# GpSimd's gathers in an edge loop: waiting for the group two places back

## The chip, the cores and the metric

The kernel runs on one core of one Trainium2 chip. Its time is what one execution takes on the device, in microseconds (us); lower is better. Three executions were timed and one more was profiled.

## The reference, cut to what matters

The reference applies four residual blocks to a graph of 8192 nodes with 128 features. The change lies in the second, a mixture of four experts whose gates come from graph attention over 524,288 random edges:

```python
h = (x_flat @ W_gat).reshape(M, HEADS, NUM_EXPERTS)
a_src = (h * att_src).sum(-1)
a_dst = (h * att_dst).sum(-1)
e = leaky_relu(a_src[src] + a_dst[dst], 0.2)
ee = exp(e - segment_max(e, dst)[dst])
alpha = ee / (segment_sum(ee, dst)[dst] + 1e-16)
agg = segment_sum(h[src] * alpha[:, :, None], dst) + b_gat
scores = layernorm(agg).reshape(M, HEADS, NUM_EXPERTS).mean(1)
...                                   # top 2 of 4 experts, softmax of the two: g
hh = gelu(x @ W1[ei] + b1[ei])
out = out + g[..., None] * (hh @ W2[ei] + b2[ei])
```

## The kernel before, in words

The edges were sorted into records earlier: `rec` holds, for each slot, the destination's place within its partition block and the number of the source row. The function `edge_gates` walks through them. Its stage "edges" is one loop over *rounds*, five in this execution, and each round has four *chunks* (`RG = 4`). A chunk is 16 columns (`CK = 16`) of 128 edges, one edge for each partition. Each chunk number g of a round has buffers of its own: `RC[g]` (the records, loaded by SyncE, line 1113), `GT[g]` (the gathered rows of the table `tab`, 24 floats each) and `OH[g]` (the one-hots of the destinations).

What one chunk does:

- GpSimd (the queue POOL) waits for `gt_read` (VectorE has read this GT buffer's last content, line 1263) and for `rc_in[g]` (the records are there), and then issues 16 gathers, line 1165. Each is an indirect DMA of 128 rows into one column of `GT[g]`.
- TensorE transposes the one-hots (line 1434), ScalarE copies them out of PSUM (line 1354, `OHT`), TensorE looks up the destinations' logits with them (line 1442), and VectorE adds up the result (lines 1243 to 1247).
- VectorE waits for the chunk's 16 gathers (line 1250), computes the logits z (lines 1252 to 1255) and the next chunk's one-hots (line 1184), ScalarE takes the exponential (line 1359), VectorE forms the weighted messages `VP` (lines 1262 to 1268), TensorE scatters them by one-hot matmuls (line 1452), and VectorE sums (lines 1193, 1194) and issues comparisons that count repeated edges (lines 924, 925; TensorE counts them in line 1459).

In the first four rounds (`LEAD = 4`, 16 chunks, the *leading* rounds) the experts' feed-forward of 512 nodes is woven into each chunk, on TensorE and ScalarE: for each of the four experts two hidden matmuls (line 1412) into `HP`, two GELUs (line 1365) that empty it, output matmuls (lines 1420 and 1423), one copy (line 1372) and one store. TensorE's order in a chunk is written out by hand: hidden 0, look-up, hidden 1, output 0, hidden 2, half of the counts, output 1, the other half, hidden 3, output 2, scatter, output 3. ScalarE's is: GELUs 0, the copies `OHT`, GELUs 1, copy of output 0, exponential, GELUs 2, copy 1, GELUs 3, copies 2 and 3. The exponential and the GELU need different tables, so each exponential has a table load ahead of it and another behind it. In the last round (4 chunks, the *late* round) there are no experts, and VectorE makes three sets of count comparisons in a chunk instead of one.

The gathers are paced (`PACE = 4`). The semaphore `gt_in[g]` rises by 16 for each gather that has landed. Ahead of gathers 4, 8 and 12 of a chunk GpSimd waits until all gathers of the same chunk issued so far have landed (line 1163). Ahead of the first gather of a chunk there is no such wait. After each wait stands a `sem_inc` on a semaphore that nothing waits for.

Of the kernel before, what the change touches and what calls it, by code (L numbers as in the profile page):

```python
# [946 lines left out]
def edge_gates(nc, ident, rec, tab, tab_out, rows, ctl, repeat, classes, b_gat, ln_gamma, ln_beta, G, XT, W1, b1, W2, b2, y, YB, y_in):  # L947
# [12 lines left out]
    CK = 16  # L960
    RG = T // CK
# [11 lines left out]
    PACE = 4  # L973
# [3 lines left out]
    with Phase(nc, "gat") as ph:  # L977
# [9 lines left out]
        RC = [ph.sbuf(f"RC{k}", [P, CK, 2], I32) for k in range(RG)]  # L987
        rc_in = [ph.sem(f"rc_in{k}") for k in range(RG)]
        with Phase(nc, "pre") as pp:
# [7 lines left out]
            with nc.Block() as block:  # L997
                @block.sync
                def _(sp):
                    sp.dma_start(RC[0][:], rv[:, 0:CK, :]).then_inc(rc_in[0], 16)  # L1000
# [37 lines left out]
        with Phase(nc, "edges") as pr:  # L1038
# [48 lines left out]
            dve_step, node_ok, node_exp, passed, counted, last_in, id_ok = pr.sems(  # L1087
                "dve_step", "node_ok", "node_exp", "passed", "counted", "last_in", "id_ok")
            w_in, b2_clear, b2_in, b2_ok, h_ok, hid_ok, y_ok, y_used = pr.sems(
                "w_in", "b2_clear", "b2_in", "b2_ok", "h_ok", "hid_ok", "y_ok", "y_used")  # L1090
            y_out = [pr.sem(f"y_out{e}") for e in range(NE)]
            gt_in = [pr.sem(f"gt_in{k}") for k in range(RG)]
            START, IN_CHUNK, AHEAD, AMID, AT_END = 11, 21, 10, 1, 16
            far = 1 << 21

            def rounds_of(eng):
                return eng.value_load(ctl[0:1, 1:2], min_val=LEAD + 1, max_val=MOST)

            def levels_of(eng):
                return eng.value_load(levels[0:1, 0:1], min_val=1, max_val=MOST_LEVELS)  # L1100

            def begin(eng, l):
                eng.wait_ge(level_ok, l + 1)
                eng.sem_inc(passed, 1)
                return eng.value_load(offs[0:1, 0:1], min_val=0, max_val=far)

            with nc.Block() as block:
# [36 lines left out]
                @block.gpsimd  # L1144
                def _(pool):
                    nc.gpsimd.iota(node_no[:], pattern=[[1, P]], base=0, channel_multiplier=0,  # L1146
                                   allow_small_or_imprecise_dtypes=True).then_inc(counted, 1)
                    nc.gpsimd.iota(value, pattern=[[1, P], [0, GC]], base=0, channel_multiplier=0,
                                   allow_small_or_imprecise_dtypes=True).then_inc(value_ok, 1)
                    pool.wait_ge(tab_out, 16)  # L1150
                    rounds = rounds_of(pool)
                    n = levels_of(pool)
                    with pool.Fori(0, n) as l:
                        off = begin(pool, l)
                        with pool.Fori(0, rounds) as r:
                            for g in range(RG):
                                pool.wait_ge(gt_read, (off + r) * RG + g + 1)
                                pool.sem_inc(passed, 1)
                                pool.wait_ge(rc_in[g], (off + r) * 16 + 16)
                                pool.sem_inc(passed, 1)  # L1160
                                for c in range(CK):
                                    if c and c % PACE == 0:
                                        pool.wait_ge(gt_in[g], (off + r) * (16 * CK) + 16 * c)
                                        pool.sem_inc(passed, 1)
                                    pool.indirect_dma_start(GT[g][:, c, :], None, tab,  # L1165
                                                            bass.IndirectOffsetOnAxis(ap=RC[g][:, c, 1:2], axis=0)).then_inc(gt_in[g], 16)

                @block.vector
                def _(dve):
# [12 lines left out]
                    def one_hots(g):  # L1182
                        now(nc.vector.tensor_copy(df[:], RC[g][:, :, 0]))
                        now(nc.vector.tensor_tensor(OH[g][:], node_no[:].unsqueeze(1).to_broadcast([P, CK, P]),
                                                    df[:].unsqueeze(2).to_broadcast([P, CK, P]), ALU.is_equal))
                        dve.sem_inc(oh_ok, 1)

                    def gather_sums(g, seen):
                        dve.wait_ge(sc_ok, seen)
                        dve.sem_inc(passed, 1)  # L1190
                        for h in range(2):
                            o = g * CK + h * HK
                            now(nc.vector.tensor_reduce(red[h][:], OUT[h][:, 0:HK * 3 * VW].rearrange("p (c k v) -> p c v k", c=HK, k=3), AX.X, ALU.add))
                            now(nc.vector.tensor_tensor(acc[:, o:o + HK, :], acc[:, o:o + HK, :], red[h][:], ALU.add))
                        dve.sem_inc(acc_ok, 1)
# [16 lines left out]
                    def heads(x):  # L1212
                        return x.rearrange("p c (h e) -> p c h e", h=NH)

                    def over(x):
                        return x.unsqueeze(3).to_broadcast([P, x.shape[1], NH, NE])

                    def among(x, n):
                        return x.unsqueeze(1).to_broadcast([P, n, x.shape[1]])
# [13 lines left out]
                    def late_hots(g, r):  # L1233
                        for i in range(g * IN_LATE, (g + 1) * IN_LATE):
                            dve.wait_ge(late_used, (off + r) * LATE_SETS + i + 1)
                            dve.sem_inc(passed, 1)
                            count_hots((1 + i) % 2, EARLY_SETS + i, late_hot)

                    def chunk(r, g, l, leading):
                        k = (off + r) * RG + g  # L1240
                        dve.wait_ge(lk_ok, k + 2)
                        dve.sem_inc(passed, 1)
                        now(nc.vector.tensor_reduce(adv[:], LK[:, 0:CK * 3 * NH].rearrange("p (c k h) -> p c h k", c=CK, k=3), AX.X, ALU.add))
                        dve.sem_inc(lk_read, 1)
                        now(nc.vector.tensor_tensor(lim[:], adv[:], among(ext[:, 0:NH], CK), ALU.add))
                        now(nc.vector.scalar_tensor_tensor(out=most[:], in0=lim[:], scalar=0.2, in1=lim[:], op0=ALU.mult, op1=ALU.max))
                        now(nc.vector.tensor_scalar(most[:], most[:], shift[:], None, ALU.subtract))
                        if not leading:
                            late_hots(g, r)
                        dve.wait_ge(gt_in[g], (off + r) * (16 * CK) + 16 * CK)  # L1250
                        dve.sem_inc(passed, 1)
                        now(nc.vector.tensor_tensor(lg[:], GT[g][:, :, HE:HE + NH], adv[:], ALU.add))
                        now(nc.vector.scalar_tensor_tensor(out=z[:], in0=lg[:], scalar=0.2, in1=lg[:], op0=ALU.mult, op1=ALU.max))
                        now(nc.vector.tensor_tensor(z[:], z[:], most[:], ALU.subtract))
                        now(nc.vector.tensor_scalar(z[:], z[:], LEVEL, None, ALU.min))
                        dve.sem_inc(z_ok, 1)
                        dve.wait_ge(rc_in[(g + 1) % RG], (off + r) * 16 + (16 if g + 1 < RG else 32))
                        dve.sem_inc(passed, 1)
                        one_hots((g + 1) % RG)
                        dve.wait_ge(w_ok, k + 1)  # L1260
                        dve.sem_inc(passed, 1)
                        now(nc.vector.tensor_tensor(heads(val[:, :, NH:VW]), heads(GT[g][:, :, 0:HE]), over(val[:, :, 0:NH]), ALU.mult))
                        dve.sem_inc(gt_read, 1)
                        now(nc.vector.tensor_copy(VP[:, :, 0, :], val[:]))
                        now(nc.vector.tensor_tensor(rem[:], val[:], VP[:, :, 0, :], ALU.subtract))
                        now(nc.vector.tensor_copy(VP[:, :, 1, :], rem[:]))
                        now(nc.vector.tensor_tensor(rem[:], rem[:], VP[:, :, 1, :], ALU.subtract))
                        now(nc.vector.tensor_copy(VP[:, :, 2, :], rem[:]))
                        dve.sem_inc(vp_ok, 1)
                        gather_sums(g, k + 1)  # L1270
                        if leading:
                            add_counts(same_used, l * EARLY_SETS + r * RG + g + 1)
                            count_hots((g + 1) % 2, r * RG + g + 1, same_hot)
                        else:
                            add_counts(late_used, (off + r) * LATE_SETS + (g + 1) * IN_LATE + 2)
# [4 lines left out]
                    with dve.Fori(0, n) as l:  # L1280
                        off = begin(dve, l)
# [288 lines left out]
class LoopSteps:  # L1570
# [10 lines left out]
    def now(self, ins):  # L1581

        self.eng.wait_ge(self.sem, self(ins))
# [1412 lines left out]
```

## Time and profile before

| | |
|---|---|
| median of three timed executions | 3402.65 us (3397.93 to 3403.32) |
| the profiled execution's own time | 3400.26 us |
| its span, first to last instruction | 3398.6 us |
| mean granted TensorE clock over the span | 0.905 |
| edges stage, about | 1720 to 2318 us of the span |
| its 16 leading chunks, line 1252 of the first to that of the 16th | 1751.24 to 2165.02 us |
| TensorE / VectorE / ScalarE / GpSimd busy in 1751 to 2165 | 354.6 / 193.1 / 185.4 / 254.1 of 414 us |

How to read it: the share of busy time is an average. An engine that is busy half of the time can still set the pace if the others wait for it, and the granted clock, a share of the full 2.4 GHz, tells how fast TensorE was allowed to run in a stretch: 0.5 is the lower level, 1.2 GHz, and a value between is a mixture of the two over that stretch.

### The profile page before, as it was taken

The numbers are of one execution on the slowest core, as the hardware profiler recorded it, in microseconds if no ns is written. First come the engines' busy times: TensorE is split into PE (matmuls) and PEld (weight loads), VectorE is DVE, ScalarE is ACT, GpSimd is POOL, SyncE is SP. The second block draws the span as 40 slices with busy tenths as digits, with TensorE's granted clock in tenths as the row PEclk, the third lists the DMA queues.
The fourth block names the chain that finished last, engine by engine and source line by source line (L and its number), as shares of the span: only waits on it lengthen the run. The fifth ranks groups of instructions, "written<-read, shape, count | busy, mean of one in ns | idle before, by whom it ended". The sixth has DMA issues, their size and how long they took to land. (4 is left out here: it accounts for less than half of the span.)

```text
span 3398.6 us, 54152 instructions
## 1 busy us (share of the span) xinstructions
PE 2498.4 (74%) x16350; PEld 1670.6 (49%) x16350; DVE 2272.1 (67%) x4140; ACT 1368.7 (40%) x2278; POOL 1103.7 (32%) x1035
## 2 busy tenths in 40 slices
PE   0342122699999999999458888751579999959993
PEld 0342122444444444444436666551568888836662
DVE  9999899778878788787654444478844444423333
ACT  6220100478878788786524444300421111112221
POOL 0000200677777500000046666650002222224442
PEclk9999999899999999999569899755589999979997
DMA  5999799455645445452131111115335555434446
GB/s 174 364 358 410 307 393 379 158 175 178 216 157 205 175 170 209 165 207 91 50 50 46 47 48 48 35 7 188 113 122 160 157 160 160 128 104 129 126 124 200
DMA packets 233818, 568.58 MB, mean 167 GB/s; under 512 B 52113, under 2 KB 93944, under 8 KB 225134
## 3 DMA queue, kind: packets, MB, share of 16 engines
q1 hardware_dynamic: 146006, 376.34, 32.3%
q10 hardware_dynamic: 56152, 163.80, 13.0%
q0 software_dynamic: 31552, 27.13, 3.6%
q8 instruction: 51, 0.84, 0.1%
q14 instruction: 57, 0.47, 0.0%
HBM read 443.12 MB, written 125.87 MB: 167 GB/s over the span
## 5 line engine op out<-in xcount | busy, mean ns | idle before, releaser
L1885 PE MATMUL at_out<-at_pt,top_H 128*128 128x512 f32 x2048 | 930.8, 601 | 29.8 <-ACT at_agg L1737 29.8
L1727 ACT ACTIVATE at_rl<-at_qrow,at_less,at_steep 128x512 f32<-128x512 f32 x1024 | 742.9, 803 | 81.4 <-DVE at_pt L1813 56.7
L1813 DVE SCALAR_TENSOR_TENSOR at_pt<-at_rl,at_turned 128x1024 f32<-128x1024 f32 x512 | 626.6, 1224 | 155.0 <-PE at_out L1885 84.7
L1885 PEld LDWEIGHTS at_out<-at_pt,top_H 128*128 128x128 f32 x2048 | 372.7, 190 | 433.2 <-issue 390.4
L2104 PE MATMUL at_out<-at_parts,at_a 128*128 128x258 f16 x4096 | 461.0, 273 | 11.4 <-ACT at_parts L2133 11.4
L2104 PEld LDWEIGHTS at_out<-at_parts,at_a 128*128 128x128 fp8e4 x4096 | 399.4, 98 | 65.0 <-issue 11.5
L907 POOL DMA_INDIRECT rec<-at_part x304 | 395.0, 1299 | 106.6 <-issue 89.5
L1165 POOL DMA_INDIRECT edges_GT<-tab,gat_RC x320 | 341.4, 1067 | 226.5 <-DMA edges_GT<-tab,gat_RC 144.6
L2052 POOL DMA_INDIRECT slots<-at_Y,at_dest x128 | 122.8, 960 | 398.4 <-DVEq L2278 362.3
L652 PE MATMUL pack_bp<-top_weights,sort_recs 128*128 128x8 bf16 x1696 | 76.0, 170 | 233.7 <-DMA sort_recs<-in_adj_dram 233.7
L2550 PE MATMUL ex_hp<-ex_XS,ex_WB 128*128 128x512 f32 (+1 forms) x472 | 218.3, 599 | 2.0 <-DMA ex_WB<-wts 2.0
L2656 POOL DMA_INDIRECT y<-ex_YS,ex_to x156 | 153.3, 983 | 201.0 <-DVE ex_YS L2637 161.2
L2616 DVE TENSOR_TENSOR ex_HH<-ex_SU,ex_hp 128x512 f32<-128x512 f32 (+1 forms) x118 | 81.0, 686 | 164.0 <-ACT ex_SU L2594 164.0
L652 PEld LDWEIGHTS pack_bp<-top_weights,sort_recs 128*128 128x128 fp8e4 x1696 | 61.9, 106 | 249.0 <-DMA sort_recs<-in_adj_dram 143.0
L1412 PE MATMUL edges_hp<-top_H,edges_up 128*128 x256 | 155.4, 740 | 39.2 <-ACT f_YB L1365 22.0
L1146 POOL IOTA edges_node_no<- 128x128 f32 x1 | 0.2, 238 | 551.0 <-POOLq L67 551.0
L2594 ACT ACTIVATE ex_SU<-ex_hp 128x512 f32<-128x512 f32 (+1 forms) x118 | 70.3, 595 | 236.3 <-PE ex_hp L2550 236.3
L1804 DVE TENSOR_SCALAR at_turned<-at_packed 128x512 uint16<-128x512 uint16 x520 | 148.7, 287 | 0.0
L1423 PEld LDWEIGHTS edges_yp<-edges_down,f_YB 128*128 128x128 f32 x1024 | 132.0, 201 | 19.0 <-issue 16.4
L1459 PE MATMUL edges_lk<-f_YB 128*128 128x64 bf16 x928 | 119.2, 301 | 28.5 <-DVE f_YB L925 28.5
L861 PE MATMUL bucket_bp<-top_weights,bucket_raw 128*128 128x8 bf16 x960 | 43.9, 170 | 127.2 <-DMA bucket_raw<-in_adj_dram 127.2
L397 POOL DMA_DIRECT2D packed_adj<-sort_recs x18 | 13.5, 752 | 370.1 <-ACT sort_recs L560 370.1
(550 smaller groups left out, 3577.4 us busy)
## 6 DMA issues: line engine op xcount, KB each, us to landing
sort_recs<-in_adj_dram SPq DMA_DIRECT2D x212, 512.0 KB, 8.9
at_adj<-in_adj_dram SPq DMA_DIRECT2D x192, 512.0 KB, 7.3
adjT<-at_turned ACTq DMA_DIRECT2D x64, 1024.0 KB, 5.0
at_a<-adjT SPq DMA_DIRECT2D x128, 512.0 KB, 3.5
bucket_raw<-in_adj_dram ACTq DMA_DIRECT2D x120, 512.0 KB, 10.2
ex_WB<-wts SPq DMA_DIRECT2D x42, 533.0 KB, 3.6
y<-f_YB ACTq DMA_DIRECT2D x64, 256.0 KB, 2.4
f_YB<-y SPq DMA_DIRECT2D x16, 1024.0 KB, 10.5
```

The lines of the kernel that those rows point to most:

```text
L652: ins = nc.tensor.matmul(BP[:, u % 2, o:o + WORDS // 4], raw_bits[s % NR][:, k * P:(k + 1) * P, 0], weights[:], start=True, stop=True)
L907: pool.indirect_dma_start(rec, bass.IndirectOffsetOnAxis(ap=part[h][:, c, 2:3], axis=0), part[h][:, c, 0:2], None, bounds_check=LAST, oob_ ...
L1165: pool.indirect_dma_start(GT[g][:, c, :], None, tab, bass.IndirectOffsetOnAxis(ap=RC[g][:, c, 1:2], axis=0)).then_inc(gt_in[g], 16)
L1412: nc.tensor.matmul(HP[:, k, :], up[:, e, k * P:(k + 1) * P], XT[:, bass.ds(slab[0] * GQ, GQ), :], start=True, stop=True).then_inc(h_ok, 1)
L1423: ins = nc.tensor.matmul(YP[:, q * D:(q + 1) * D], HH[e % 2][k][:, q * P:(q + 1) * P], down[:, e, k, :], start=False, stop=(q == GQ - 1 an ...
L1727: ins = nc.scalar.activation(RL[v % NBUF][:, k, :], qrow[:], ACT.Relu, bias=less[:], scale=steep[:, u:u + 1])
L1804: ins = nc.vector.tensor_scalar(planes[m % 2][:, :, :, b, :], PK[:, m * JP:(m + 1) * JP, :].rearrange("p j (t w) -> p j t w", t=RT), b, 0x ...
L1813: nc.vector.scalar_tensor_tensor(out=PT[v % NBUF][:], in0=RL[v % NBUF][:], scalar=1.0, in1=AT[v // VP % 2][:, 2 * (v % VP):2 * (v % VP) + ...
L1885: ins = nc.tensor.matmul(OUT[:], H[:, u, :], PT[v % NBUF][:, k, :], start=(u == 0), stop=(u == T - 1))
L2104: ins = nc.tensor.matmul(OUT[:, g, x, 0:2 * D1], ones[c % NBUF][:, j, x * P:(x + 1) * P], parts[:, u].rearrange("p k d -> p (k d)"), start ...
L2550: ins = nc.tensor.matmul(HP[0:n, k, s, :], WB[b][:, w:w + n], XS[b][:], start=True, stop=True)
L2656: pool.indirect_dma_start(y, bass.IndirectOffsetOnAxis(ap=to[b][:, q:q + 1], axis=0), YS[b][:, q, :], None, bounds_check=2 * N - 1, oob_is ...
```

## The change

The semaphore of a chunk's gathers is split in two: groups of four gathers with an even number (0 and 2) raise `gt_in[g][0]`, those with an odd number `gt_in[g][1]`, each by 64 for a group. Ahead of a group GpSimd waits for the group two places back. For groups 2 and 3 that is group 0 or 1 of the same chunk; for groups 0 and 1 it is group 2 or 3 of the chunk before. For the first chunk of a round, the wait for group 2 of the fourth chunk stands at the end of the round before, and there is none for group 3. A chunk thus has four waits and not three, apart from the first chunk of a round, which has two and the one at the round's end. VectorE waits for both semaphores of a chunk. The gathers themselves are the same.

```diff
-            gt_in = [pr.sem(f"gt_in{k}") for k in range(RG)]
+            gt_in = [[pr.sem(f"gt_in{k}_{j}") for j in range(2)] for k in range(RG)]
...
                                 for c in range(CK):
-                                    if c and c % PACE == 0:
-                                        pool.wait_ge(gt_in[g], (off + r) * (16 * CK) + 16 * c)
+                                    j = c // PACE
+                                    if c % PACE == 0 and j < 2 and g:
+                                        pool.wait_ge(gt_in[g - 1][j], (off + r) * (8 * CK) + 8 * CK)
+                                        pool.sem_inc(passed, 1)
+                                    if c % PACE == 0 and j >= 2:
+                                        pool.wait_ge(gt_in[g][j - 2], (off + r) * (8 * CK) + 4 * CK)
                                         pool.sem_inc(passed, 1)
                                     pool.indirect_dma_start(GT[g][:, c, :], None, tab,
-                                                            bass.IndirectOffsetOnAxis(ap=RC[g][:, c, 1:2], axis=0)).then_inc(gt_in[g], 16)
+                                                            bass.IndirectOffsetOnAxis(ap=RC[g][:, c, 1:2], axis=0)).then_inc(gt_in[g][j % 2], 16)
+                            pool.wait_ge(gt_in[RG - 1][0], (off + r) * (8 * CK) + 8 * CK)
+                            pool.sem_inc(passed, 1)
...
-                        dve.wait_ge(gt_in[g], (off + r) * (16 * CK) + 16 * CK)
-                        dve.sem_inc(passed, 1)
+                        for j in range(2):
+                            dve.wait_ge(gt_in[g][j], (off + r) * (8 * CK) + 8 * CK)
+                            dve.sem_inc(passed, 1)
```

## Rows read from the trace of the kernel before

**Rows 1.** The page's list of groups: busy, mean ns | idle before, releaser

```profile
L907 POOL DMA_INDIRECT rec<-at_part x304 | 395.0, 1299 | 106.6 <-issue 89.5
L1165 POOL DMA_INDIRECT edges_GT<-tab,gat_RC x320 | 341.4, 1067 | 226.5 <-DMA edges_GT<-tab,gat_RC 144.6
```

**Rows 2.** Waits, 1720 to 2300 us: us in total, times, longest us

```profile
POOL edges_GT L1165 <- DMA edges_GT<-tab,gat_RC: 144.6, 60, 3.3
DVE edges_lg L1252 <- DMA edges_GT<-tab,gat_RC: 121.5, 16, 9.4
...
PE edges_hp L1412 <- ACT f_YB L1365: 22.0, 11, 4.0
```

**Rows 3.** Timeline of GpSimd, around the start of a chunk at 2026.03: start, us

```profile
2021.01 0.95 POOL L1165 DMA_INDIRECT edges_GT<-tab,gat_RC  x1 [2.16 <-DMA edges_GT<-tab,gat_RC]
...
2026.03 0.95 POOL L1165 DMA_INDIRECT edges_GT<-tab,gat_RC  x1 [0.30 <-issue]
...
2034.11 0.95 POOL L1165 DMA_INDIRECT edges_GT<-tab,gat_RC  x1 [2.17 <-DMA edges_GT<-tab,gat_RC]
```

**Rows 4.** Busy us of each engine in the 15 leading laps, sum and mean

```profile
sum 413.78, PE 354.40 PEld 263.89 DVE 193.14 ACT 185.41 POOL 254.03; mean PE 23.63 PEld 17.59 DVE 12.88 ACT 12.36 POOL 16.94
```

**Rows 5.** Waits of TensorE, 1751 to 2165 us

```profile
PE edges_lk L1442 <- ACT edges_OHT L1354: 33.8, 30, 3.0
PE edges_hp L1412 <- ACT f_YB L1365: 18.3, 10, 4.0
PE edges_yp L1420 <- ACT f_YB L1372: 7.2, 15, 0.5
```

**Rows 6.** Timeline of TensorE: two stalled chunks, last hidden matmul to scatter

```profile
2005.17 3.75 PE L1412 MATMUL edges_hp<-top_H,edges_up 128*128 x4 [1.80 <-ACT f_YB L1365]
...
2011.70 0.62 PE L1452 MATMUL edges_out<-edges_VP,edges_OH 128*128 128x60 bf16 x16
...
2059.91 1.96 PE L1412 MATMUL edges_hp<-top_H,edges_up 128*128 x4 [1.59 <-ACT f_YB L1365]
...
2063.70 0.62 PE L1452 MATMUL edges_out<-edges_VP,edges_OH 128*128 128x60 bf16 x16
```

**Rows 7.** Timeline of TensorE: hidden matmuls 1 and 2 behind two look-ups

```profile
1991.83 1.96 PE L1412 MATMUL edges_hp<-top_H,edges_up 128*128 x4
...
1995.62 1.88 PE L1412 MATMUL edges_hp<-top_H,edges_up 128*128 x4
...
2073.69 3.75 PE L1412 MATMUL edges_hp<-top_H,edges_up 128*128 x4
...
2080.10 1.88 PE L1412 MATMUL edges_hp<-top_H,edges_up 128*128 x4
```

**Rows 8.** The instructions of line 1165

```profile
DMA to landing us min/median/max: 2.3/2.6/5.0
```

**Rows 9.** Timeline of VectorE: the first chunk's gathers are awaited

```profile
1751.24 0.23 DVE L1252 TENSOR_TENSOR edges_lg<-edges_GT,edges_adv 128x64 f32<-128x64 f32 x1 [9.43 <-DMA edges_GT<-tab,gat_RC]
```

**Rows 10.** Timeline of ScalarE and TensorE in the chunk of 2050

```profile
2050.57 1.88 PE L1412 MATMUL edges_hp<-top_H,edges_up 128*128 x4
2051.00 0.58 ACT L1372 COPY f_YB<-edges_yp 128x512 f32<-128x512 f32 x1 [1.46 <-PE edges_yp L1423]
...
2056.23 2.09 PE L1459 MATMUL edges_lk<-f_YB 128*128 128x64 bf16 x16
```

**Rows 11.** A late lap: busy us of PE, PEld, DVE, ACT, POOL; clock, DMA, GB/s

```profile
2207.60:2236.51 28.91, 15.55 (x144) 14.58 (x144) 20.52 (x46) 2.19 (x3) 16.50 (x16) 0.50 0.13 8
```

**Rows 12.** Timeline: a gather beside line 1184, one beside line 925

```profile
2001.81 2.29 DVE L1184 TENSOR_TENSOR edges_OH<-edges_node_no,edges_df 128x2048 bf16<-128x2048 f32 x1
...
2002.82 2.10 POOL L1165 DMA_INDIRECT edges_GT<-tab,gat_RC  x1 [0.30 <-issue]
...
2017.88 0.97 POOL L1165 DMA_INDIRECT edges_GT<-tab,gat_RC  x1 [0.30 <-issue]
2017.94 0.69 DVE L925 TENSOR_TENSOR f_YB<-f_YB 128x1024 bf16<-128x1024 bf16 x1
```

## The prediction

> **What bounds the kernel now.** I read the page first: its list of groups gives line 1165, the gather, 226.5 us of idle time ahead of it, 144.6 us of that behind its own transfers [rows 1]. That is a count of idle time on an engine that may not matter, so next I asked who waits for whom in the edges stage [rows 2]. Two of its rows belong together: GpSimd waits 60 times for gathers (three paced waits in each of 20 chunks, 2.4 us each), and VectorE waits 16 times, 121.5 us in all, for the same gathers. There are 20 chunks, 16 in the leading rounds and 4 in the last round, so every leading chunk has its VectorE waiting for the gathers and no late chunk has.
>
> Next, how GpSimd spends a chunk [rows 3]. A gather takes 0.95 us and the next starts 0.30 us after it, so 1.255 us each; at a paced wait the gap is 2.16 us instead of 0.30. The first gather of a chunk follows with 0.30 us too, although two waits and two increments stand ahead of it: a wait that is already met costs nothing that can be seen.
>
> Now the lap of the loop. Between the first and the sixteenth arrival at line 1252 there are 15 laps of 27.59 us (413.78 / 15) [rows 4], and GpSimd's own lap is the same: 16.94 us busy, 16 gaps of 0.30 (4.9), and three waits that add some 1.95 each (5.8) make 27.6. GpSimd therefore sets the pace of the leading rounds.
>
> But is anything close behind? This decides the size. In the same 15 laps TensorE is busy 354.40 us and waits 33.8 us for the turned one-hots, 18.3 us for the hidden units of ScalarE and 7.2 us for its copies [rows 4, 5]; together 413.7, the whole time. So TensorE has only one wait that gathers can cause: the 18.3 us ahead of the matmul of line 1412. How: the late gathers make z late, ScalarE stands at the exponential's table load of line 1359 and behind it stand the two GELUs that must empty HP before the last expert's matmul. Over all 16 leading chunks it is 22.0 us in 11 chunks [rows 2]. The VectorE wait of 7.6 us per lap is mostly slack, not gain.
>
> TensorE's own time holds a second part. After such a stall the matmuls often run at the lower of the two clock levels: from the stalled matmul of line 1412 to the scatter of line 1452 it took 6.53 us in one chunk (2005.17 to 2011.70) and 3.79 us in another (2059.91 to 2063.70) [rows 6]. In the 16 chunks the excess over 3.79 is 2.71, 2.12, 1.69, 1.49, 2.90, 2.74 and 2.34 us in seven chunks that stalled there, nothing in the other four that stalled and nothing in the five that didn't: 16.0 us. The same drop comes behind the look-up, which the change does not touch: from the matmul of line 1412 after it to the next one takes 3.79 us at full clock (1991.83 to 1995.62) and up to 6.41 (2073.69 to 2080.10) [rows 7]; 12 of 15 laps show it, 20.2 us in all, 1.35 a lap.
>
> **The change part by part.** *GpSimd's waits.* Sixty waits for groups just issued become waits for the group two back. Its last gather was issued one whole group, some 5.0 us (4 x 1.255) plus its own 1.25 earlier, and gathers land 2.3 to 5.0 us after issue, 2.6 in the median [rows 8], so each wait should be met on arrival and cost 0, as at a chunk's start today. GpSimd's free lap is 16.94 + 16 x 0.305 = 21.8 us. The first chunk's gathers end 3 x (2.41 - 0.30) = 6.3 us sooner, at 1744.9 instead of 1751.2; VectorE has stood there since 1741.8 (1751.24 less its wait of 9.43) [rows 9], so up to 3 us of that one wait stay, inside the slack.
>
> *What is next.* TensorE's lap without its gather stalls: (413.8 - 18.3 - 13.65 of lower clock) / 15 = 25.5 us (13.65 is the 16.0 less the sixteenth chunk's 2.34). It exceeds 21.8, so GpSimd gains 3.7 us of room every lap, runs ahead to the four buffers and then stands at gt_read, which harms nobody. ScalarE: with z early, table loads and exponential (1.28 + 0.26 + 1.28) start when the first output copy ends, 2051.6 in one chunk, and the GELUs (1.26) end at 2055.7; TensorE, whose third hidden matmul started at 2050.57, reaches the next at 2058.3 [rows 10]. VectorE is 12.9 of 27.6 us busy. SyncE reloads a buffer's indices when its chunk has been read, which is also what lets GpSimd refill it.
>
> *Queues moved past.* The gathers move earlier on GpSimd's queue alone, and nothing else is queued there in this stage. Eight gathers in a row, the last four of a chunk and the first four of the next, already run today at 0.95 us each and end with a 2.17 us wait like the others [rows 3], so eight in flight build up no backlog. More than that, steadily, this trace doesn't show for gathers; the nearest rows are the scatters of line 907, eight issued ahead of a wait, 1.30 us mean in a stage with far more transfers [rows 1]. Even (1.30 + 0.30) x 16 = 25.6 is only TensorE's lap. I take 1.06 and keep 1.30 for the range.
>
> *Added.* Four more semaphores, one more wait and increment per chunk on VectorE, one more at a round's end on GpSimd: met when reached, so 0; at most 0.05 us x 4 in the late round, where VectorE is on the path.
>
> *The late round.* Line 1252 waits for no gather there (16 waits in 20 chunks) [rows 2]; a lap is 28.9 us, VectorE busy 20.5 of it [rows 11]. It starts earlier by the whole gain and stays as it is: 0.
>
> *Sum.* 22.0 + 16.0 = 38.0 us. Behind the stage a barrier holds all engines, and nothing there can take it back. The profiled execution took 3400.26 us (span 3398.6), so 3362.3; the median of the runs is 3402.65, 2.4 higher, and I place the forecast on it, at **3365**. Bounds of the terms: the 22.0 is waiting and goes if the gathers are early. The 16.0 goes fully if clock drops follow the stalls, and not at all if they only move. The look-up's 20.2 may vanish, or grow from 1.35 to the dearest seen, 2.62 a lap (+19).
>
> **The rivals.** (a) *GpSimd is held by VectorE and stays the bound.* One gather in most chunks takes 2.10 us instead of 0.95, and it overlaps the one-hot comparison of line 1184, 2.29 us long; yet a gather beside line 925 took 0.97 [rows 12]. If free-running gathers stood still during all comparisons of a lap, 2.29 + 4 x (0.42 + 0.69) = 6.7 us, GpSimd's lap would be 20.1 + 6.7 = 26.8: 6.3 + 15 x (27.6 - 26.8) = 18 us gained, 3384. The Trainium skill (SBUF — State Buffer, SBUF: two separate sides) states this as a rule: while VectorE runs an instruction that takes both ports, GpSimd is locked out of the shared pair and cannot write the descriptors of its DMAs. By that rule the time would be the 3384, and the trace bears it out for one comparison per chunk and not for the four pairs. Chance 0.08.
> (b) *The clock recovers everywhere.* With no stall the drops behind the look-up vanish as well: another 20 us, 3345. For it: three of 15 look-ups ran at full clock. Against it: two of the five look-ups that followed a chunk without a stall or a drop in its second half ran full, three did not. Chance 0.12.
> (c) *The waits aren't met*: with more gathers in flight they land over 6.3 us after issue, and GpSimd keeps its lap: no change, 3403. The longest landing today is 5.0. Chance 0.04.
> (d) *Slower: the clock.* TensorE's clock drops in both places of every lap, behind the look-up (2.62) and at the last hidden matmul (2.90): 5.5 us a lap. The gain of 38.0 counts on 1.35, so it decides from 1.35 + 38.0 / 15 = 3.9 us a lap on; at 5.5 it gives 15 x 5.5 - 20.2 - 38.0 = +24 us, 3427. For it: the late round runs at 0.50 of full speed, the 1.2 GHz level [rows 11]; against it: there TensorE is busy 15.55 of 28.91 us, 54%, here it would be 89% ((354.4 - 13.65) / 381.8). Chance 0.04.
>
> **How the numbers follow.** Main case 0.72, its own range 3350 to 3378: it holds half of the lower-clock term either way. With (a) at 3384 and (b) at 3345 the range is 3343 to 3387; the tails of the three cases, (c) and (d) stay out of it. A measurement of this kernel tells 0.2%, 6.8 us, from no change. Faster: main, (a) and (b), 0.92; within: (c), 0.04; slower: (d), 0.04.
>
> **What would show it.** The three waits per chunk on line 1165 gone, gathers every 1.25 us until gt_read holds them; line 1252 waiting in at most the first chunk; TensorE's wait of line 1412 on ScalarE near 0; leading laps of 25.5 us with VectorE now waiting for lines 1452 and 1442; late laps unchanged at 28.9. I am wrong if the gather itself grows to 1.3 us or more, if the 1412-to-1452 stretch stays over 3.79 without a stall ahead of it, or if the look-up's drops change by more than 1 us a lap.

## The result and the profile after

| | before | changed |
|---|---|---|
| median | 3402.27 us (3397.93 to 3403.32, 4 runs) | 3349.71 us (3348.95 to 3352.20, 4 runs) |
| ratio | 1 | 0.9853, 95% interval [0.9839, 0.9866]; by the two medians alone 0.9846 |
| the profiled execution | 3400.26 us | 3352.20 us |
| span | 3398.6 us | 3350.6 us |
| line 1252, now 1259: first to 16th arrival | 413.78 us | 369.06 us |

The change makes the kernel 1.5% faster, 52.6 us by the medians and 48.1 us by the two profiled executions. Lines behind the edit have moved by 4 to 7: the gather is line 1169 now, z 1259, the hidden matmul 1419, its GELU 1372, the look-up 1449, the scatter 1459.

First, who waits for whom in the edges stage of the changed kernel (us in total, times, longest), against [rows 2] and [rows 5]:

```profile
PE edges_lk L1449 <- ACT edges_OHT L1361: 43.8, 40, 4.2
...
POOL edges_GT L1169 <- DMA edges_GT<-tab,gat_RC: 11.3, 37, 0.3
...
PE edges_yp L1427 <- ACT f_YB L1379: 7.7, 16, 0.5
...
DVE edges_lg L1259 <- DMA edges_GT<-tab,gat_RC: 2.4, 1, 2.4
```

GpSimd's waits fell from 144.6 us to 11.3, and these are 37 times the 0.30 us that lie between any two gathers. VectorE waits for gathers once, 2.4 us, in the first chunk. TensorE's 22.0 us ahead of the hidden matmul are gone from the list, and nothing has taken their place there.

Second, the gathers themselves: lengths in ns (min/median/max), and time to landing. Shortest and median are as they were; the longest landing is 5.4 us and not 5.0 [rows 8]:

```profile
L1169 POOL DMA_INDIRECT edges_GT<-tab,gat_RC x320: 947/952/3028, 1722.4 to 2160.2; - x160
...
DMA to landing us min/median/max: 2.3/2.6/5.4
```

From the second chunk's first gather (1744.45) to the last chunk's (2140.40) there are 18 laps of 22.0 us. The last gather starts at 2160.2, 124 us earlier than before (2284.6).

Third, busy time in the 15 leading laps, against [rows 4]:

```profile
core 0: us, PE busy (x) PEld busy (x) DVE busy (x) ACT busy (x) POOL busy (x), PEclk, DMA share, GB/s
1745.64:2114.70 369.06, 327.97 (x2460) 252.49 (x2460) 194.93 (x436) 187.37 (x258) 287.31 (x269) 0.97 0.25 53
```

A lap is 24.60 us (369.06 / 15). TensorE does the same 15 laps of work in 328.0 instead of 354.4 us, because its granted clock is 0.97 instead of 0.91. It and its own waits (33.9 for the one-hots, 7.2 for the copies) fill the whole time, so TensorE is the bound now.

Fourth, the stretches of TensorE that tell the clock, against [rows 6, 7]. Two neighbouring look-ups, each from the hidden matmul behind it to the next:

```profile
1965.44 1.96 PE L1419 MATMUL edges_hp<-top_H,edges_up 128*128 x4
...
1969.24 1.88 PE L1419 MATMUL edges_hp<-top_H,edges_up 128*128 x4
...
1988.93 3.52 PE L1419 MATMUL edges_hp<-top_H,edges_up 128*128 x4
...
1994.29 1.88 PE L1419 MATMUL edges_hp<-top_H,edges_up 128*128 x4
```

3.80 us and then 5.36. In the 15 laps of this execution the drop comes behind every second look-up, 7 times (1.57, 1.69, 1.49, 1.69, 1.57, 1.68 and 1.64 us, 11.3 in all) where the kernel before had 12 (20.2 us). The stretch from the last hidden matmul to the scatter is 3.73 or 3.74 us in all 16 chunks.

From TensorE's first hidden matmul of the stage to the scatter of the 16th chunk it took 447.05 us before and takes 397.49 now. The 49.6 us are 22.0 of waiting, 16.0 of lower clock behind it, 8.9 of lower clock behind the look-ups, and 2.7 of small differences (a stalled chunk's gap is 0.17 us longer than its recorded wait, for one). The stage began 1.6 us later than before (first hidden matmul at 1730.51 against 1728.94), so the span is 48.0 us shorter. The late round is unchanged: its three laps took 86.44 us and take 86.38.

### The profile page after: what moved, and what is told of

Its sections match the earlier page's. It is cut to its first block and busy times, and to the rows that moved or that the text cites. A ratio compares the mean times of both kernels' runs of the same rounds, so it can differ in the third digit from the quotient of the medians.

```text
span 3350.6 us, 54182 instructions
## 1 busy us (share of the span) xinstructions
PE 2471.1 (74%) x16350; PEld 1660.4 (50%) x16350; DVE 2274.1 (68%) x4140; ACT 1371.2 (41%) x2278; POOL 1106.0 (33%) x1035
## 5 line engine op out<-in xcount | busy, mean ns | idle before, releaser
L1419 PE MATMUL edges_hp<-top_H,edges_up 128*128 x256 | 135.3, 655 | 17.2 <-issue 17.2
```

The costliest lines, as they stand in the source:

```text
L1419: nc.tensor.matmul(HP[:, k, :], up[:, e, k * P:(k + 1) * P], XT[:, bass.ds(slab[0] * GQ, GQ), :], start=True, stop=True).then_inc(h_ok, 1)
```

## The experiments

All times are medians; the kernel before is timed beside each group of runs, on the same chip. It took 3394.6, 3394.5 and 3395.2 us there, about 7 us less than on the first chip, so kernels are compared with the one beside them.

**Fewer, more and no paced waits.** Only the constant of the kernel before is changed; at 16 no wait is left.

```diff
-    PACE = 4
+    PACE = 8        # e1;  2 in e2, 16 in e3
```

> The kernel before with one paced wait per chunk (after eight gathers) instead of three. Theory A (the gathers' lap sets the pace of the leading rounds until it falls below TensorE's): GpSimd's lap becomes 22.0 + 1.95 = 23.9 us, still below TensorE's 24.6, so the time is that of the changed kernel, 3350 within 5 us. Rival B (each wait removed is worth a share of the gain): two of three waits are gone, so two thirds of 52 us, 3367.

> The kernel before with seven paced waits per chunk, one for every two gathers. Theory A: GpSimd's lap becomes 27.6 + 4 x 1.95 = 35.4 us; the 16 leading chunks cost 16 x 7.8 = 125 us more, and the four late chunks, whose lap of 28.9 us now lies below GpSimd's, some 25 us more: about 3550. Rival B (waits off the path): 3402.

> The kernel before with no paced wait at all; VectorE still waits for all 16 gathers of a chunk. Up to a whole chunk and more may be in flight. Theory A: no wait of the changed kernel costs anything, so the same time, 3350 within 4 us, gathers of 1.07 us mean, landing in 2.6 us. Rival C (pacing protects the queue): gathers of 1.3 us or more or landings above 5 us, and 3360 or more.

One wait: 3351.9 us, ratio 0.9874 [0.9857, 0.9890]. No wait: 3351.0, 0.9875 [0.9858, 0.9891]. Seven waits: 3599.5, 1.0606 [1.0587, 1.0625]. The changed kernel took 3350.3 and 3351.1 beside the same kernel before (below). So taking away two of three waits gives all of the gain, not two thirds, and the third gives nothing that can be told: rival B is out. C is out as well: 3351.0 us is below its 3360, and the median gather of the kernel without waits takes the same 0.952 us (its trace gives no landing times):

```profile
L1165 POOL DMA_INDIRECT edges_GT<-tab,gat_RC x320: 947/952/2926, 1720.9 to 2158.4; - x160
```

The kernel with one wait sits on the edge. Its wait is 3.1 us each (62.5 / 20) and its leading lap 24.88 us, which GpSimd fills (17.31 us busy, a gap of 3.00, 15 of 0.30) and TensorE too. VectorE still waits a little for gathers. TensorE lost something by it once in the profiled execution, 2.26 us of waiting ahead of a last hidden matmul and 2.6 us of lower clock behind it; that execution took 3358.7 us, the slowest of the four:

```profile
POOL edges_GT L1165 <- DMA edges_GT<-tab,gat_RC: 62.5, 20, 5.1
...
DVE edges_lg L1252 <- DMA edges_GT<-tab,gat_RC: 39.0, 16, 7.5
```

With seven waits theory A expected 3550 and the time was 49 us above that. The sign and the mechanism hold, the price of a wait didn't: I had taken 1.95 us each, as with three waits. With seven a gap is 389.0 / 140 = 2.78 us over the stage, and 280.7 / 105 = 2.67 in the 15 leading laps, where it was 100.3 / 45 = 2.23 with three waits; with one it was 3.00. The leading lap is 37.47 us (562.10 / 15), and GpSimd fills it: 16.0 us busy, seven gaps of 2.67 (18.7) and nine of 0.30 (2.8).

```profile
POOL edges_GT L1165 <- DMA edges_GT<-tab,gat_RC: 389.0, 140, 5.4
```

The late laps become 45.1, 45.0 and 40.1 us instead of 28.9, longer than the gaps alone make them. In the late round, where VectorE issues its count comparisons in long runs, two gathers stood still beside such a run, for 4.56 and 5.91 us instead of 0.95. The longer one ended 0.82 us behind the last comparison of the run (2437.00 against 2436.18):

```profile
2431.09 5.91 POOL L1165 DMA_INDIRECT edges_GT<-tab,gat_RC  x1 [3.06 <-DMA edges_GT<-tab,gat_RC]
...
2435.49 0.69 DVE L925 TENSOR_TENSOR f_YB<-f_YB 128x1024 bf16<-128x1024 bf16 x1
```

**The exponential later.** This asks whether ScalarE's stand is the cause or only the place where late gathers show. The kernel before, with

```diff
                                     leave(l, q, u + e - 1, e - 1)
-                                    if e == 1:
+                                    if e == 2:
                                         weights_of(k)
```

> The kernel before, all three waits kept, with ScalarE's exponential put behind the copy of output 1 instead of output 0, so that a late z no longer holds up the GELUs of the third expert. Theory A: TensorE's 22 us of waiting at the hidden matmul go, but the lap stays that of the gathers, 27.6 us, and the waiting turns up elsewhere: 3402 within 7 us. Rival D (the path runs through ScalarE's stand at the table load, and the gathers have slack of their own): most of the gain comes without any change of the gathers, 3365 or less.

3395.9 us against 3394.6, ratio 1.0005 [0.9995, 1.0014]. TensorE's waits in 1751 to 2165 us:

```profile
PE edges_out L1452 <- DVEq L1269: 35.0, 15, 3.4
PE edges_lk L1442 <- ACT edges_OHT L1354: 30.9, 30, 3.0
```

The wait at line 1412 is gone and 35.0 us have appeared at the scatter, which now stands for the messages of the late gathers. The gathers set the lap, and the wait goes wherever the first consumer stands. Rival D falls.

**Filling the look-up's wait.** The gain that the forecast lacked came mostly from the clock behind the look-ups, 8.9 us. To see what a drop hangs on, I put TensorE work with no use into that wait of the changed kernel. It changes no result.

```diff
                             ins.then_inc(turned, 1)
                         pe.wait_ge(lk_read, k + 1)
                         pe.sem_inc(passed, 1)
+                        for f in range(12):            # 24 in e7
+                            nc.tensor.matmul(LK[:, 256:384], OH[g][:, f % CK, :], identB[:], start=True, stop=True)
```

> The changed kernel, unaltered, on the chip of the next two runs, so that they can be compared with it. Theory A: 1.3 to 1.5% below the kernel before; TensorE's clock drops behind 7 or 8 of 15 look-ups.

> The changed kernel with 12 extra matmuls of 128x128 columns (bf16, into a part of the look-up's PSUM bank that nobody reads) between the transposes and the look-up matmuls, where TensorE otherwise waits 1.34 us for ScalarE's copy. They leave the order and all waits as they are; the output is the same. Theory E (the lower clock behind a look-up comes from the thin work and the wait there): fewer than 3 of the 12 look-ups that wait 1.34 us drop, those with 2.95 us of wait still do, 5 to 7 us less than the changed kernel. Rival F (the drops come at their own times): the same count of drops, and the time within 3 us of the changed kernel.

> The same with 24 extra matmuls, about 1.5 us at full clock, which fills the wait of 1.34 us and half of the 2.95 us one. Theory E: no drop or one behind the 12 short waits and fewer behind the three long ones, 8 to 11 us less than the changed kernel, less 15 x 0.2 us that the filling overruns the wait. Rival F: the overrun only, up to 5 us more than the changed kernel.

The changed kernel took 3350.3 us here, with 12 extra matmuls 3345.2 and with 24 3342.0 (ratios to the kernel before 0.9869 [0.9853, 0.9886], 0.9853 [0.9836, 0.9869] and 0.9842 [0.9825, 0.9858]). The runs with 12 all lie below those without; between 12 and 24 the single runs overlap. With either filling all 12 look-ups of the leading laps that used to wait 1.34 us (1.34 to 1.40) ran at full clock: no drop, where 4 of these 12 dropped without filling. The three at the start of a round, where ScalarE loads a table first, still dropped, with 24 as well, against what theory E expected there; with 12 extra matmuls like this:

```profile
1936.90 0.34 PE L1451 MATMUL edges_lk<-gat_near,edges_OHT 128*128 128x12 bf16 x8 [2.30 <-ACT edges_OHT L1361]
1937.81 0.36 PE L1451 MATMUL edges_lk<-gat_near,edges_OHT 128*128 128x12 bf16 x8 [0.57 <-ACT edges_OHT L1361]
1938.10 3.75 PE L1419 MATMUL edges_hp<-top_H,edges_up 128*128 x4
...
1944.78 1.88 PE L1419 MATMUL edges_hp<-top_H,edges_up 128*128 x4
```

That is 6.68 us for 3.80 of work. Rival F is out: what TensorE does in the look-up's wait decides on the drop. Whether the idle time counts or the missing work, filling can't tell apart, as it changes both; and the length of the idle time alone does not decide, as the stage's very first look-up, ahead of the 15 laps, stood idle for 2.62 us with 24 extra matmuls and the stretch behind it took 3.80 us, no drop. The run with 24 lost part of its gain in the late round, where the filling runs at the lower clock and is not hidden (laps of 30.5, 29.1 and 29.8 us instead of 29.1, 28.5 and 28.5 beside it).

**Filling in the leading rounds alone, in both kernels.**

```diff
-                    def look_up(k, g):
+                    def look_up(k, g, fill=0):
...
-                                look_up(k, g)
+                                look_up(k, g, 24 if g else 48)     # the leading rounds' call only
```

> The changed kernel with extra matmuls in the look-up's wait of the leading rounds alone: 48 in the first chunk of a round, where the wait is 2.95 us, 24 in the others. Theory E: the drops behind the first chunks go too, 3 x 2 us, and the late laps come back to 28.9 us from 29.9, 4 us: 8 to 10 us less than the run with 24 everywhere, 3333. Rival F: the long waits come with a table load and drop for another reason; only the late laps come back, 3338.

> The kernel before, its three paced waits kept, with the same extra matmuls. Theory A: the gathers set the lap, so full clock behind the look-ups only lengthens TensorE's waits elsewhere: within 4 us of the kernel before. Rival G (the clock drops behind the look-ups are on the path of the kernel before as well): 15 to 20 us less.

> The changed kernel on the chip of these two runs, for comparison: 3350 within 3 us, drops behind about every second look-up.

On the changed kernel: 3337.3 us against 3351.1 for the changed kernel beside it and 3395.2 for the kernel before, ratio to the latter 0.9829 [0.9812, 0.9845]. All 16 stretches behind look-ups are 3.79 or 3.80 us, the lap is 23.69 us (355.40 / 15), and the granted clock is 1.00 throughout:

```profile
1745.63:2101.03 355.40, 338.38 (x2876) 269.99 (x2875) 194.72 (x435) 187.15 (x257) 276.38 (x258) 1.00 0.21 55
```

The time lies 4 us above what theory E said (3333) and so nearer to rival F's 3338; it is the trace that decides for E here, as no drop is left behind the long waits. The two profiled executions, 3346.6 us with 24 everywhere and 3337.9 here, are 8.7 us apart, as E said; that of the run with 24 was the slowest of its four. The changed kernel showed 7 drops in 15 laps on both other chips, too.

On the kernel before, the same filling gives 3395.4 us, ratio 1.0003 [0.9994, 1.0013]. Behind its look-ups all 15 laps ran at full clock as well, so 20 us of lower clock were taken away, and nothing came of it. Its TensorE waits:

```profile
PE edges_hp L1412 <- ACT f_YB L1365: 28.8, 14, 3.7
```

28.8 us in 14 waits instead of 18.3 in 10. Of what the clock gave, 10.5 us went into this wait and 5.3 us into lower clock behind it (the excess over 3.79 us from the last hidden matmul to the scatter is 18.9 us in the 15 laps instead of 13.65); the 15 laps took 410.75 us instead of 413.78, which the median does not show. Rival G falls. The same edit is worth 14 us on the changed kernel and nothing on the one before: the gathers were the bound there, TensorE is the bound here.

## Why the prediction was right, and what it missed

The forecast was 3365 us in 3343 to 3387; the time was 3349.7. The gain was 52.6 us where some 38 were forecast. The mechanism, the gathers' lap with TensorE's right behind it, was right, and one term of the sum was mis-sized. The main case's own range, 3350 to 3378, ended just above the measured time, and its stated reason, half of the 16.0 us either way, gives only 3357 to 3373. That the time lies in the range is owed to rival (b) having been let into it, and by the count of drops (b) came true by not quite half. Step by step:

- *The gathers' lap is the lap of the leading rounds.* Right, and shown from three sides: seven waits make GpSimd's lap and the loop's 37.5 us; moving ScalarE's stand and lifting TensorE's clock in the kernel before change nothing.
- *A wait for the group two back is met on arrival.* Right: 37 recorded waits of 0.30 us, the plain gap. The kernel with no wait is no faster. Forecast of GpSimd's free lap 21.8 us, measured 22.0.
- *22.0 us of waiting go.* Right: 0 left.
- *16.0 us of lower clock behind those waits go too.* Right: all 16 stretches 3.73 or 3.74 us.
- *The look-up's drops stay at 1.35 us a lap.* Wrong, and the largest miss: they fell to 0.76 (11.3 / 15), 8.9 us of gain that the sum didn't have. I had made the full disappearance a rival (b) at 0.12 and the unchanged count the main case, and 5 of 12 went. TensorE's lap was 24.6 and not 25.5 us, 0.6 of that by the drops. It is less than the 1 us a lap that the prediction named as the sign of being wrong. The runs show what the rows before could not: the drop goes when the wait is filled. In all four executions whose gathers held up nothing (the profiled one above, two more of the changed kernel, and the kernel without waits) 7 of 15 dropped: the three behind a long wait and in each round one of the three behind a short one, not always the same. In the kernel before, 9 of the 12 short ones did. Why fewer drop without the stalls, no run settles.
- *GpSimd runs ahead to the four buffers and stands at gt_read.* Wrong, without a price. With 22.0 against 24.6 it gains 2.6 us a lap, 39 us in 15 laps, under two chunks of room; the laps of its first gathers stay even to the end.
- *The first chunk waits up to 3 us.* 2.4.
- *The late round stays.* Right: 86.38 us for 86.44.
- *Rival (a), GpSimd held by VectorE.* GpSimd is held, by all of these comparisons, but at a much smaller price than the 6.7 us a lap of the rival. In each kernel one gather in most chunks lasts 2.1 to 3.0 us, and it is the one that runs beside the comparison of line 1184 (1190 now):

```profile
1845.12 2.29 DVE L1190 TENSOR_TENSOR edges_OH<-edges_node_no,edges_df 128x2048 bf16<-128x2048 f32 x1
1845.21 3.02 POOL L1169 DMA_INDIRECT edges_GT<-tab,gat_RC  x1 [0.30 <-issue]
...
1786.89 0.69 DVE L925 TENSOR_TENSOR f_YB<-f_YB 128x1024 bf16<-128x1024 bf16 x1
1786.98 1.43 POOL L1169 DMA_INDIRECT edges_GT<-tab,gat_RC  x1 [0.30 <-issue]
```

  The first gather started 0.09 us behind the comparison and ended 0.82 us after it (1848.23 against 1847.41); before, one that started 1.01 us behind it ended 0.82 us after it too (2004.92 against 2004.10) [rows 12]. It stands still until VectorE is done. The Trainium skill (SBUF — State Buffer, SBUF: two separate sides) says that of the two engines the one that starts first gets the shared port pair for its whole instruction; where the comparison starts first, the trace agrees. Where the gather starts first, neither is seen to wait: 11 comparisons of line 1190 began 0.24 to 0.44 us behind a gather and took their 2.29 us, and the gathers 0.95.

  The comparisons of lines 924 and 925 hold a gather in the same way. The second one started 0.09 us behind a comparison of line 925 and ended 0.83 us after it (1788.41 against 1787.58). The row that the prediction went by, a gather of 0.97 us, had begun 0.06 us ahead of its comparison [rows 12]. A gather of the leading laps loses at most the rest of the comparison that it started in, some 0.5 us beside these short ones. That is 1.3 us a lap beside line 1190 and 0.4 beside line 925; with 0.2 beside other instructions of VectorE it makes GpSimd's lap 22.0 us, not the 20.1 of undisturbed gathers nor the rival's 26.8. Only in the late round did a gather stand still through a whole run of comparisons, as the seven-wait kernel shows above; why there and not in the leading laps stays open.

Of the 52.6 us by the medians, 48.1 are in the two profiled executions; of the rest, 2.5 us are that the profiled execution of the changed kernel was the slowest of its four, and 2.0 that the one of the kernel before lay below its median.

## What to carry to other kernels

A wait on what was just issued costs about a landing each time (gaps of 2.2 to 3.0 us here instead of 0.30, with 2.6 us from issue to landing in the median), and one on the group two back costs nothing where a group takes longer to issue (5.0 us here) than a transfer to land (2.6 us). But only as many of these waits have a price as it takes to bring the issuing engine's lap under the next engine's. So compute both laps before counting a gain: here the removed idle time of GpSimd was 133 us, VectorE's 119 us, and the kernel gained about 50, of which TensorE's own wait and its lower clock behind it had told 38. VectorE's instructions belong into GpSimd's lap, too: they held its gathers for 1.9 us of 22.0. An edit that gives nothing under one bound can be worth having under the next, as the filling was.

## What the runs showed of the hardware that was not expected

- TensorE's clock level can be bought with useless work. In the changed kernel 24 matmuls of 128 columns (48 where a table load lengthens the wait) in TensorE's wait at each look-up raise the granted clock of the leading laps from 0.97 to 1.00 and shorten the kernel by 13.8 us (3351.1 to 3337.3), although TensorE is busy 338.4 instead of 328.0 us.
- Twelve such matmuls were enough for the waits of 1.34 us and not for those of 2.95 us, of which 2.3 us stayed idle; with 24 there too, where 1.6 to 1.7 us stayed idle, all three still dropped. With 48, which left 0.3 to 0.4 us, none did.
- Gathers are issued at one per 1.37 us (22.0 / 16) for 400 us with no wait that costs anything, and still land 2.6 us after issue in the median.
- A gather that starts while VectorE runs a comparison of line 1190, 924 or 925 ends 0.81 to 0.88 us after that comparison, whichever of the three it is, in 72 of 75 cases in the trace of the changed kernel. The other three started within 0.03 us of the comparison's start and took their 0.95 us.
